# First-layer weights stored behind the context in one DRAM tensor, and their fold multiplied ahead of the opening products

**Profiler page.** The page is one execution under the profiler, slowest core; times in us unless marked ns, Lnnn a source line. Parts: engine busy times, 40 slices in busy tenths (PEclk is TensorE's granted clock), DMA queues, the critical chain, the costliest instruction groups (busy, mean ns, idle before and its releaser), DMA issues.

```text
span 397.0 us, 9145 instructions; the slowest of 8 cores (394.8 to 397.0 us)
## 1 busy us (share of the span) xinstructions
PE 378.5 (95%) x3172; PEld 318.0 (80%) x3172; DVE 262.4 (66%) x1029; ACT 229.9 (58%) x762; POOL 241.1 (61%) x221
## 2 busy tenths in 40 slices
PE   7799999799998998999999999989999999999996
PEld 6456796588887987798898889877879998888885
DVE  4887638798989788746444645676783699971202
ACT  2687619999888968659526648657674441111100
POOL 2496965889765638878415437787778755950000
PEclk9999988999999999999999999999999999999999
DMA  7814364132501001543301001130411133400002
GB/s 212 245 30 105 109 142 124 55 105 64 152 2 54 2 2 54 157 137 107 107 0 55 2 2 54 54 107 2 82 54 54 54 107 106 140 21 1 0 9 98
DMA packets 9661, 29.51 MB, mean 74 GB/s; under 512 B 1168, under 2 KB 1552, under 8 KB 9616
## 3 DMA queue, kind: packets, MB, share of 16 engines
q1 hardware_dynamic: 9472, 28.91, 25.0%
q10 hardware_dynamic: 144, 0.02, 0.0%
HBM read 27.87 MB, written 1.05 MB: 73 GB/s over the span
## 4 chain that ended last, share of the span: by engine, by line
PE 80%; DVE 6%; POOL 6%; issue 4%; ACT 3%; DVEq 0%; ACTq 0%; POOLq 0%
PE t_mm L72 15%; PE t_mm L74 14%; PE t_mm L73 14%; PE t_mm L856 9%; PE t_sc L846 4%; PE t_o L866 4%; POOL t_probs L1333 3%; PE t_sc L72 3%; PE t_sc L74 3%; PE t_sc L73 3%; PE t_o L900 3%; POOL w_lo L165 3%; ACT t_probs L1033 2%; PE t_mm L780 2%; DVE t_masked L1176 1%
## 5 line engine op out<-in xcount | busy, mean ns | idle before, releaser
L1333 POOL TENSOR_TENSOR t_probs<-t_probs,t_recip 128x512 f32<-128x512 f32 x96 | 103.2, 1079 | 63.0 <-DVE t_recip L1183 62.5
L165 POOL TENSOR_TENSOR w_lo<-stage,w_hi 128x512 fp32r<-128x512 f32 x74 | 100.6, 1379 | 23.9 <-DVE w_hi L158 17.4
L1033 ACT ACTIVATE t_probs<-t_masked,t_neg_max 128x128 f32<-128x128 f32 (+1 forms) x256 | 106.1, 419 | 6.8 <-DVE t_neg_max L1176 4.4
L1176 DVE CUSTOM_DVE_ANT_0 t_masked<-t_sc,mask 128x128 f32<-128x128 f32 (+1 forms) x256 | 67.3, 318 | 7.8 <-issue 7.7
L72 PE MATMUL t_mm<-turned_hi,w_hi 128*128 128x256 f32 x240 | 71.1, 296 | 1.4 <-DVE turned_lo L1122 1.4
L74 PE MATMUL t_mm<-turned_hi,w_lo 128*128 128x256 f32 x240 | 68.1, 284 | 0.0
L73 PE MATMUL t_mm<-turned_lo,w_hi 128*128 128x256 f32 x240 | 68.0, 284 | 0.0
L856 PE MATMUL t_mm<-identity,t_probs 128*128 128x128 f32 x384 | 58.4, 279 | 6.2 <-POOL t_probs L1333 4.9
L856 PEld LDWEIGHTS t_mm<-identity,t_probs 128*128 128x128 f32 x384 | 43.5, 141 | 19.5 <-POOL t_probs L1333 10.4
L1017 ACT ACTIVATE t_probsT<-t_mm 128x512 f32<-128x512 f32 x62 | 36.8, 594 | 33.0 <-PE t_mm L856 32.0
L1033 ACT ACTIVATION_READ_ACCUMULATOR t_probs<-t_masked,t_neg_max 128x1 f32 x256 | 48.8, 191 | 0.0
(11 more groups left out here) (168 smaller groups left out, 785.4 us busy)
## 6 DMA issues: line engine op xcount, KB each, us to landing
stage<-in_weights SPq DMA_DIRECT2D x37, 512.0 KB, 3.7
stage<-in_ctxT SPq DMA_DIRECT2D x4, 512.0 KB, 4.0
t_rows<-in_rows SPq DMA_DIRECT2D x2, 768.0 KB, 5.9
l_c_sb<-in_ctx SPq DMA_DIRECT2D x4, 256.0 KB, 6.6
x_cur<-in_x SPq DMA_DIRECT2D x4, 256.0 KB, 7.0
t_r<-in_ctx SPq DMA_DIRECT2D x2, 512.0 KB, 6.6
out<-t_probsT SPq DMA_DIRECT2D x3, 256.0 KB, 2.1
t_r<-in_rows SPq DMA_DIRECT2D x1, 512.0 KB, 7.7
```

Source lines behind the costliest of these rows:

```text
L165: pool.tensor_tensor(lo, source(self.stage(n)), as_f32(hi), ALU.subtract).then_inc(self.lo_done, 1)
L1033: last = act.activation(probs[:, t % RING, cols], masked[:, t % RING, cols], ACT.Exp, scale=-1.0, bias=neg_max[:, t % RING, n:n + 1], accu ...
L1176: last = dve.tensor_tensor_reduce(out=masked[:, t % RING, cols], in0=sc[t % TOGETHER][:, cols], in1=mask, scale=-1.0, scalar=-MASKED, op0= ...
L1333: pool.tensor_tensor(p, p, recip[:, t % RING, 0:H].unsqueeze(2).to_broadcast([P, H, BANK // H]), ALU.mult).then_inc(scaled, 1)
```

**Starting point.**

- timed runs: 397.18 us median of 3 (396.92 to 397.53)
- profiled execution, slowest core (core 3): span 397.0 us; spans of the 8 cores 394.8 to 397.0 us
- PE busy: 378.5 us (95%)
- DVE busy: 262.4 us (66%)
- POOL busy: 241.1 us (61%)
- ACT busy: 229.9 us (58%)
- DMA: 29.51 MB, mean 74 GB/s
- granted TensorE clock, mean: core 2 and core 3 0.993, the others 0.999 to 1.000
- chain that ended last: PE 80%, DVE 6%, POOL 6%, issue 4%, ACT 3%

**Task.**

```python
def _L0_xattn_ref(x_c, x_s, Wn, bn, Wm, bm, Wl, bl, Wo, bo):
    Mn = _conv1x1(Wn, bn, _inorm(x_c))          # W: 128x128, x: 128x512 per batch entry
    Mm = _conv1x1(Wm, bm, _inorm(x_s))
    A = softmax(einsum('bct,bcs->bts', Mn, Mm), axis=-1)
    Ml = _conv1x1(Wl, bl, x_s)
    Mo = einsum('bcs,bts->bct', Ml, A)
    return _conv1x1(Wo, bo, Mo) + x_c
...
x = _L0_xattn_ref(x, ctx_2048, ...)             # then grouped-query, gated and
x = _L1_xattn_ref(x, ctx_2048, ...)             # latent attention with an MLP
x = _L2_xattn_ref(x, ctx_2048, ...)
x = _L3_xattn_ref(ctx_2048, x, ...)
```

**Change tried.** The four 128x128 weights of layer 0 lose their own DRAM tensor: the host appends them, as a fifth 128x512 entry, to each core's context tensor, and the one load reads them from there, at the same place in the order of loads and with the same bytes. The two fold matmul groups move from behind Mm of entry 0 to ahead of the whole slot loop, behind the wait for the weights. ScalarE's two copies of the fold move from behind the high part of Mn to ahead of its slot loop. The `spin` matmuls ahead of the fold go from 12 to 9.

```diff
-SPINS = {"fold": 12, "Mm": 0, "Mn": 2, "high": 0}
+SPINS = {"fold": 9, "Mm": 0, "Mn": 2, "high": 0}
...
                 if b == 0:
-                    sp.dma_start(l0.w_sb[:, :, :], a["l0_weights"]).then_inc(l0.w_loaded, 16)
+                    sp.dma_start(l0.w_sb[:, :, :].rearrange("p n c -> p (n c)"), a["ctx"][B]).then_inc(l0.w_loaded, 16)
...
                 last.then_inc(mm_done, 1)
-                if w == "Mm" and b == 0:
-                    pe.wait_ge(core.cols_loaded, 16)
-                    pe.matmul(sc[2][:, 0:P], l0.Wl, l0.WoT, start=True, stop=True)
-                    pe.matmul(sc[3][:, 0:1], l0.WoT, core.col("bl"), start=True, stop=True).then_inc(l0.folded, 1)
...
             pe.wait_ge(l0.made, 2)
             spin("fold")
             pe.wait_ge(l0.w_loaded, 16)
+            pe.wait_ge(core.cols_loaded, 16)
+            pe.matmul(sc[2][:, 0:P], l0.Wl, l0.WoT, start=True, stop=True)
+            pe.matmul(sc[3][:, 0:1], l0.WoT, core.col("bl"), start=True, stop=True).then_inc(l0.folded, 1)
...
-                if w == "Mn" and b == 0:
-                    act.wait_ge(l0.folded, 1)
-                    act.activation(l0.WolT[:, :], sc[2][:, 0:P], ACT.Copy).then_inc(l0.fold_kept, 1)
-                    act.activation(l0.bol[:, :], sc[3][:, 0:1], ACT.Identity, bias=core.col("bo")).then_inc(l0.fold_kept, 1)
...
             act.wait_ge(l0.aux_ready, 3)
+            act.wait_ge(l0.folded, 1)
+            act.activation(l0.WolT[:, :], sc[2][:, 0:P], ACT.Copy).then_inc(l0.fold_kept, 1)
+            act.activation(l0.bol[:, :], sc[3][:, 0:1], ACT.Identity, bias=core.col("bo")).then_inc(l0.fold_kept, 1)
             for s in range(-L0_TILES - 2, SLOTS):
...
-        "l0_weights": np.stack([l0("Wn").T, l0("Wm").T, l0("Wl"), l0("Wo").T], axis=1),
...
+    l0_weights = np.concatenate([l0("Wn").T, l0("Wm").T, l0("Wl"), l0("Wo").T], axis=1)
...
-        split = {"x": f("x")[own], "ctx": ctx, ...
+        split = {"x": f("x")[own], "ctx": np.concatenate([ctx, l0_weights[None]]), ...
```

More of the change, by code:

```diff
@@ L1450, in layout @@
         ctxT = ctx.reshape(GROUPS, GP, DC, P).transpose(0, 3, 2, 1).reshape(GROUPS, P, DC * GP)
-        split = {"x": f("x")[own], "ctx": ctx, "ctxT": ctxT, "mask1": f("mask_Bx1xSxS2_ff0")[own, 0].transpose(1, 0, 2),
+        split = {"x": f("x")[own], "ctx": np.concatenate([ctx, l0_weights[None]]), "ctxT": ctxT, "mask1": f("mask_Bx1xSxS2_ff0")[own, 0].transpose(1, 0, 2),
                  "mask2": f("mask_BxS2_bf1")[own].reshape(-1), "mask3": f("mask_BxS2_ik0")[own].reshape(-1)}
```

**Predicted.** The prediction took TensorE to bound the kernel once the layer tiles run, and VectorE's chain the first 12 us. Only earlier transfers counted: 397.2 - 0.6 = 396.6 us, range 395.6 to 397.8 us.

**Effect.** New time over old: 1.003, so close to no change.

The changed kernel takes 398.33 us (median of 16 runs), the kernel before 397.32 us (median of 16); the ratio is 1.003, with a 95% interval of 1.0019 to 1.0042, so about 1.0 us was lost where 0.6 us was to be gained (398.33 - 397.32; 397.2 - 396.6). One of the 16 runs, at 433.08 us with the cores of one die at a granted clock of 0.86 to 0.92, is a slow run that the ratio leaves out.

What follows compares the result with a forecast made beforehand.

Steps and rivals of the forecast that it cites:

- Three spins fewer only lengthen a wait: Ahead of the fold, where TensorE waits for the weights: 9 spins in place of 12 were taken to cost nothing.
- The weights' tensor makes the dip in the transfers; without it context 1 lands 0.6 us earlier: Transfers from 4 to 6 us: at the earlier rate 190 KB more would move, worth 0.7 us; 0.6 us was counted.
- The order of the fold is worth little: Fold matmuls put first delay the first product by about 0.6 us; the second product ends where it did.
- The opening's chain runs through VectorE, and what it gains or loses is passed on to the end: First 12 us: in-order VectorE starts 0.6 us earlier, TensorE follows, and the later TensorE-bound part passes that on.
- The way to the other side that I named: Opening: no gain from transfers, the fold's 0.6 us pushes ScalarE's high parts together, VectorE slips; 397.9 us; slower had 0.20.

**Why the prediction was wrong.**

The main cause of the loss is the `spin` count. With 12 matmuls on the identity put back into the changed kernel, and all else left changed, it took 397.35 us, the time of the kernel before (397.48 us on that chip); with 9 in place of 12 in the kernel before, and nothing else, it took 398.69 us. The sum had this term at nothing and 0.6 us of gain from the transfers; the spins cost 1.0 to 1.2 us (398.33 - 397.35; 398.69 - 397.48), and the transfers gave no gain that shows.

- **"Three spins fewer only lengthen a wait": this is the step that failed.** They were costed as time in which TensorE waits anyway, but in this opening they are the work on which its clock rises. Each of these spins, and each product behind them, is two matmul records in the trace (a pair), so 18 spin records remain of 24. On cores where all 18 ran at the low clock they take 4.21 us and end at 5.74 us; 24 of them last until 5.9 to 7.0 us. In the kernel before, the products of Mn ran at the full clock on all eight cores (1.10 us a pair). In the changed kernel they were slowed on four of eight (1.32 to 1.92 us): on cores 1, 4 and 5 the clock had not risen yet when Mm began (2.05 to 2.08 us a pair), on core 0 it rose, and fell back to 0.50 for the stretch from 8 to 10 us after TensorE had sat idle for 1.78 us. With 12 spins too, two cores of the kernel before had a partly slowed Mm pair (1.30 and 1.45 us), but VectorE did not wait for it. The Trainium skill (page "TensorE: Matmul & The Clock Gate", section "What's actually happening") says that the throttled state is the default and that activity releases the throttle; the trace agrees: the records of core 5's spins in the kernel before last 421 ns in the median, at the low clock, and 274 ns at the least, once it is up; with 9 spins none of that core's is under 421 ns.
- **How it reaches the end.** A slowed Mm and Mn on core 5 moved the high part of Mn on ScalarE from 9.80 to 10.84 us; VectorE, which works in order, waited 0.77 us for it and made Mn's low part, and behind it its first row maximum of the scores, later. Over all six profiled kernels (48 cores) the maximum starts 2.7 us after that low part; on the 14 cores with a slowed Mn pair the low part starts 0.7 us after the high part, right behind it, and on the others 0.8 to 2.5 us after it, so that there VectorE never waits for the high part. From the maximum to its end a core needs the same 381.5 us, but for two cores of the kernel before that lost 1.6 us later, at a granted clock of 0.81, so the delay reaches the core's span in full: in the kernel before with 9 spins the core with the latest maximum (15.03 us) has the longest span (396.5 us), and the four whose maximum comes before 14.0 us have 394.8 to 395.3 us. The metric is the slowest of eight cores, so it is enough that the clock is late on some of them: in that kernel the mean first maximum rose by 0.3 us (13.91 to 14.22 us), the latest by 0.6 us (14.39 to 15.03 us). The changed kernel's own profiled execution was a mild one: its latest maximum, 14.27 us, is no later than before, since context 1 landed early on two of the four slowed cores (statistics from 7.52 and 7.99 us). It is the shortest of 16 runs, 397.68 us, and most others had a slowest core 0.4 to 1.1 us longer.
- **"The weights' tensor makes the dip in the transfers; without it context 1 lands 0.6 us earlier": wrong as well.** The dip stays: between 4 and 6 us the eight cores moved 167 to 178 GB/s in the mean in the three kernels with the weights behind the context, and 147 to 177 GB/s in the three with a tensor of their own. The statistics of context 1 start at 8.09 to 8.16 us in the mean of the cores in the former, at 8.03 to 8.22 us in the latter. With the placement alone the kernel took 397.54 us (ratio 0.9991 to 1.0035); and taken back from the changed kernel it moved the fold, which waits for the weights, by 0.1 us in the mean (6.59 against 6.48 us), where the cores spread from 5.7 to 7.3 us. The trace before showed slow transfers from 4 to 6 us (172 GB/s on core 3, against 267 GB/s in the 2 us ahead); that they were slow because of one tensor was an inference from their place in time. What causes the dip wasn't tried.
- **"The order of the fold is worth little": right.** With fold and copies first, weights behind the context and 12 spins, the ratio to the kernel before is 0.9999 (0.9991 to 1.0008). Against the kernel with only the weights moved, the first product started 0.4 us later (7.42 against 6.99 us in the mean of the cores) and the second ended at the same 9.4 us. That was the forecast, with 0.4 us in place of its 0.6 us.
- **"The opening's chain runs through VectorE, and what it gains or loses is passed on to the end": right,** and the loss came through it: span minus first maximum is 381.3 to 381.6 us on cores 5 and 7 before and after the change.
- **The way to the other side that I named** (397.9 us, the fold pushing ScalarE's two high parts together) came within 0.4 us of the time by luck, since its mechanism was wrong. ScalarE's high part was late, but because the products before it ran at half clock; with the clock up, the fold in the same place costs nothing.

The loss per core isn't a fixed number: by where the clock rises and where context 1 lands, a core with a slowed Mn pair had its first maximum between 13.98 and 15.12 us in these traces.

**What to carry to other kernels.**

Matmuls without a result ahead of the first real work need not be filler: here they set TensorE's clock for it. Twelve kept the Mn pair at full clock on 24 of 24 cores, nine on 10 of 24; numbers between were not tried, and how many another opening needs is not shown. When they are cut, or when the loads behind them move, compare the length of one known matmul across all cores, and not busy time or the core that happened to be slowest. Where the metric is the slowest of eight cores, a loss that hits half of them can be paid in full: in the kernel before with nine spins the four slowed cores had spans 1.2 us longer in the mean than the other four (396.3 against 395.1 us), and the time rose by 1.2 us. One profile can show a mild case.

**What the runs showed of the hardware that was not expected.**

- The granted clock in the windows can read 1.00 while the engine runs at half speed: on core 5 of the changed kernel, from 6 to 10 us, with product pairs of 2.05 and 1.92 us. There the clock records begin at 10.81 us, as the last of them ends; core 0, which rose and fell, shows 0.50.
- The moment of the rise varies from core to core with identical code and the same start at 1.53 us: the 24 spin records of the kernel before take 4.36 us on core 1 and 5.49 us on cores 4 and 6, and the clock records of these cores begin at 4.51, 7.36 and 7.71 us.
- The clock can also be lost later. Core 3 of the changed kernel opened at full clock (Mm pair 1.10 us), sat idle for 1.39 us before 11.35 us, and its windows show 0.50 from 12 to 14 us.
- Two cores of the kernel before had a third level, 0.81, for some 15 us in the same execution: spans of 396.9 and 397.0 us, where their first maxima at 13.78 and 13.86 us plus 381.5 us would give 395.3 and 395.4 us, so it cost about 1.6 us. The windows of the kernel before, core 3:

```profile
54.00:58.00 4.00, 4.00 (x32) 4.00 (x31) 1.15 (x3) 1.27 (x3) 2.21 (x2) 0.81 0.96 206
58.00:62.00 4.00, 4.00 (x53) 3.71 (x52) 2.02 (x21) 2.12 (x7) 0.55 (x2) 0.81 0.74 162
```
